# Five more filler products on TensorE in the seam behind each cross attention of a two-layer decoder

### Which function is being tuned?

```python
x = _layernorm(x + _L0_attn_ref(x, ...))                      # causal attention, 16 heads
x = _layernorm(x + _L0_xattn_ref(x, ctx_1024, ctx_1024, ...)) # cross attention with a learned temperature
x = _layernorm(x + _L0_ffn_ref(x, L0_ffn_router_w, ...))      # top 2 of 8 linear experts
x = _layernorm(x + _L1_attn_ref(x, ...))                      # Mamba: convolution, scan over 128 steps, 16 states
x = _layernorm(x + _L1_xattn_ref(ctx_1024, ctx_1024, x, ...)) # cross attention
x = _layernorm(x + _L1_ffn_ref(x, L1_ffn_gate_w, ...))        # top 2 of 8 gated experts plus a shared one
```

```python
logits = x @ router_w.T          # 128 -> 8
probs = jax.nn.softmax(logits, axis=-1)
topk_vals, topk_idx = jax.lax.top_k(probs, K_TOP)
```

### What does the change do?

In `cross_attention`, which both layers use: filler products ahead of the early gate logits (0 before, 2 after), between them and the turn of the last rows (1 before, 2 after), and behind that turn (0 before, 2 after). That is five more in each seam, ten in the program.

```diff
--- before.py
+++ after.py
@@ -1008,11 +1008,13 @@
                         keep_warm(c, pe, bank(6), 12 if half else 3)
 
         def meanwhile():
+            keep_warm(c, pe, bank(6), 2)
             routing.early_logits(pe)
-            keep_warm(c, pe, bank(6), 1)
+            keep_warm(c, pe, bank(6), 2)
 
         keep_warm(c, pe, bank(6), 4)
         turn_rows(c, pe, early_bank, routing.EARLY, meanwhile, y_read=B - 1)
+        keep_warm(c, pe, bank(6), 2)
 
     @block.scalar
     def _(act):
```

### Where does the old version spend its time?

One profiled execution on the slowest core, in us unless ns is written; L12 is line 12 of the kernel. 1 busy time (PEld: TensorE's weight loads), 2 busy tenths in 40 slices (PEclk: granted clock), 3 DMA queues, 4 the chain that ended last, 5 costly groups with the idle time before them and its releaser, 6 DMA issues. The chain is left out here.

```text
span 287.0 us, 4721 instructions; the slowest of 8 cores (279.0 to 287.0 us)
## 1 busy us (share of the span) xinstructions
PE 253.3 (88%) x1666; PEld 176.7 (62%) x1666; DVE 206.9 (72%) x389; ACT 154.6 (54%) x297; POOL 118.6 (41%) x120
## 2 busy tenths in 40 slices
PE   7879999987876887989989999799988979899992
PEld 3666878666742355854766777578866766445461
DVE  0564877779589689654865999889978976556754
ACT  2445565643558249713559896987204663454420
POOL 9022232312259174141312689768814222131331
PEclk9997999999999999986997999799999999799998
DMA  6998100000000000000002526000000000000001
GB/s 155 292 331 269 31 0 3 0 2 0 0 1 2 0 0 3 2 0 2 0 2 82 226 63 242 0 0 3 1 0 0 2 0 2 0 3 0 0 0 37
DMA packets 5894, 12.63 MB, mean 44 GB/s; under 512 B 1744, under 2 KB 3440, under 8 KB 5744
## 3 DMA queue, kind: packets, MB, share of 16 engines
q1 hardware_dynamic: 5872, 12.34, 13.6%
HBM read 11.73 MB, written 0.29 MB: 42 GB/s over the span
## 5 line engine op out<-in xcount | busy, mean ns | idle before, releaser
L1556 POOL TENSOR_TENSOR m_state<-m_state,m_c_wide 128x512 f32<-128x512 f32 x30 | 37.3, 1273 | 8.5 <-DVE m_state L1885 5.4
L1885 DVE TENSOR_TENSOR_SCAN m_state<-m_decay,psum 128x1024 f32<-128x1024 f32 x16 | 36.3, 2281 | 2.8 <-PE psum L1663 1.8
L259 POOL TENSOR_TENSOR probs<-probs,row_inv 128x512 f32<-128x512 f32 x16 | 16.5, 1044 | 48.1 <-DVE row_inv L496 48.0
L1699 PE MATMUL psum<-m_state,w_constants 128*128 128x256 f32 x128 | 32.3, 397 | 0.4 <-DVE m_state L1556 0.4
L101 POOL TENSOR_TENSOR rstd<-var_eps,minus_half 128x1 f32<-128x1 f32 (+1 forms) x18 | 11.0, 610 | 42.2 <-DVE var_eps L94 42.2
L1699 PEld LDWEIGHTS psum<-m_state,w_constants 128*128 128x128 f32 x128 | 24.2, 198 | 4.8 <-DVE m_state L1556 0.8
L66 PE MATMUL psum<-zeros 128*128 128x512 bf16 x89 | 24.2, 400 | 3.1 <-POOL zeros L251 1.3
L1788 ACT ACTIVATE m_decay<-m_delta,m_minus_a 128x254 f32<-128x254 f32 (+1 forms) x56 | 24.8, 524 | 2.9 <-DVE m_state L1885 2.8
L419 ACT ACTIVATE probs<-probs 128x512 f32<-128x512 f32 x16 | 10.1, 630 | 19.6 <-DVE probs L487 19.5
L1041 ACT ACTIVATE x_probsT<-psum 77x512 f32<-77x512 f32 x32 | 17.1, 590 | 3.7 <-PE psum L940 3.7
L940 PE MATMUL psum<-w_constants,x_probs 128*77 128x128 f32 x128 | 17.2, 278 | 1.5 <-ACT x_probs L1032 0.8
(11 more groups left out here) (280 smaller groups left out, 605.8 us busy)
## 6 DMA issues: line engine op xcount, KB each, us to landing
m_c_wide<-m_c_scratch SPq DMA_DIRECT2D x8, 512.0 KB, 5.7
w_gated<-in_gated SPq DMA_DIRECT2D x1, 1936.0 KB, 21.4
w_mamba<-in_mamba SPq DMA_DIRECT2D x1, 1013.0 KB, 17.1
w_cross<-in_cross SPq DMA_DIRECT2D x1, 519.5 KB, 9.6
w_experts<-in_experts SPq DMA_DIRECT2D x1, 516.0 KB, 13.5
w_queries<-in_queries SPq DMA_DIRECT2D x2, 256.0 KB, 4.7
w_keys<-in_keys SPq DMA_DIRECT2D x2, 256.0 KB, 5.1
w_values<-in_values SPq DMA_DIRECT2D x1, 512.0 KB, 7.0
```

The lines of the kernel that those rows point to most:

```text
L259: pool.tensor_tensor(probs[:, q % 4, :, :], probs[:, q % 4, :, :], row_inv[:, q % 4, :].unsqueeze(2).broadcast_to([P, 4, P]), ALU.mult).th ...
L1556: engine.tensor_tensor(part, part, rows, ALU.mult).then_inc(done, 1)
L1699: last = pe.matmul(sum_of(h, unit.block), c.w["ident"], columns, start=False, stop=(k > LAST - 2 * TD and half == 1 and i == len(some) - 1 ...
L1885: dve.tensor_tensor_scan(state[:, k % R, :], decay[:, k % R, :], drive_banks(k), 0.0, ALU.mult, ALU.add).then_inc(scanned, 1)
```

### How long did it take before?

| | |
|---|---|
| median of 3 runs | 288.81 us (287.09 to 316.0) |
| the profiled execution | 288.55 us, span of its slowest core (core 5) 287.0 us |
| busy share of the span on core 5 | TensorE 88%, VectorE 72%, ScalarE 54%, GpSimd 41% |
| filler products (L66) | 89, 24.2 us busy |

### What happened to the run time?

The kernel now needs 1.5% less time.

The kernel with ten more filler products takes 283.64 us in the median of 5 runs (282.66 to 314.63), the kernel before 288.28 us in the median of its 5 runs of the same session (286.77 to 316.0). The ratio is 0.9854 with a 95% interval of 0.9808 to 0.9900: faster, by 1.0 to 1.9%. Medians and ranges in this document are over all runs, and some executions of each kernel were disturbed on one die; the ratios leave those out, so a ratio is not always the quotient of two medians.

A forecast was written before the change was run, and what follows sets the result against it. The slowest core, slowed by TensorE clock falls, was taken to bound the kernel: 287.0 - 3.8 - 0.6 + 0.4 = 283.0 us, plus 1.5 us gives 284.5 us. Half to two thirds of that gain gave 286.2 us, range 284.0 to 289.3.

The forecast's parts named there:

- TensorE's short waits in the seam lie ahead of a falling clock: Seams from cross attention to experts: TensorE idles 0.57 us twice on core 5; after the first seam its clock falls to 0.50.
- A fall costs 1.6 to 3.8 us behind the first seam: From last early-seam logits to first Mamba state read, cores 1, 2, 3 and 5 were said to lose 1.6 to 3.8 us.
- A fall costs 0.6 us at most behind the second seam: Behind the second seam core 5 takes 40.4 us against 39.8 us, so a loss of 0.6 us at most.
- The fillers cost 0.3 to 0.4 us: In each seam the fifth filler, between early logits and last turn, adds up to 0.2 us; 0.3 to 0.4 us in all.
- Half to two thirds of the gain: Whole kernel: about half to two thirds of the full-clock gain expected, giving 286.2 us, as other clock falls stay.
- The sum for a clock held in full: Whole kernel: if fillers held the clock in full, core 5 would end at 283.0 us and the time be 284.5 us.
- The way to the other side, a fall that moves into the Mamba stage: Clock falls as before or later in the Mamba stage; only the added 0.4 us remains, with slowest-core scatter: 289.2 us.

### Why the prediction came out as it did

The main cause of the measured outcome: with five more wide filler products in each seam (the turns and gate logits behind a cross attention) TensorE's granted clock no longer falls behind the two cross attentions, on any core of the profiles. A fall is counted where the mean clock is under 1.00 in the 8 us from the last gate logits of the first seam, or the 6 us from those of the second; each core gives one such stretch a seam. Counted in the profiles, a seam with all five wide fillers was followed by a fall in 0 of 48 stretches (four profiles, of kernels that have them in one seam or in both); with the seam as before on 15 of 32; with five narrow products of 8 columns at the same places on 6 of 16; with only the two ahead of the early logits on 5 of 16; and with the five fillers that the kernel before has there taken out on 16 of 16. The time goes with it, 0.9854 of the time before (0.9808 to 0.9900), and 0.9895 (0.9851 to 0.9939) when repeated in another session.

The Trainium skill, "TensorE: Matmul & The Clock Gate", Part 1, states that the throttled state is the default and that activity releases it, and that the moment of a change depends on how the work falls against a free-running observation. The runs agree with the first: more work in the seam ended the falls (0 of 48), less gave one in every stretch (16 of 16). The second would fit that the same gaps of 0.56 to 0.57 us gave a fall on core 5 and none on core 0, but no run here changes the moment alone.

Step by step:

- **TensorE's short waits in the seam lie ahead of a falling clock.** Right. The two waits of 0.57 us disappeared, and the clock of 0.50 behind became 1.00.
- **A fall costs 1.6 to 3.8 us behind the first seam.** Right but for the upper end. The cores that had taken 35.5 to 37.7 us from the gate logits to the first read of the Mamba state took 33.8 to 33.9 us after. TensorE works without a pause there (4.00 of 4 us busy on core 5), so the fall goes into the path nearly whole. But the 37.7 us of core 5 hold a second fall, at 152 to 160 us in the Mamba stage (clock 0.79), worth about 0.6 us: core 3, with the same fall behind the seam and none later, took 37.1 us. The seam's own price is 1.6 to 3.3 us.
- **A fall costs 0.6 us at most behind the second seam.** Right by the rows of the kernel before. All four cores with a fall there had a tail of 40.4 us and the other four 39.8 us; after the change all have 39.8 or 39.9. TensorE waits 0.45 us for the routing weights anyway, and makes up more later. (With the old fillers taken out, deeper falls, with a mean clock down to 0.56, cost up to 1.5 us there.) But with the second seam alone treated the kernel took 285.29 us, 0.9944 (0.9911 to 0.9976) of the time before, where 0.6 us would be 0.998. That difference is not explained.
- **The fillers cost 0.3 to 0.4 us.** Too much. From the first turn to the next stage's first product the first seam takes 3.28 us in place of 3.18 on core 0, and the second 3.28 in place of 3.27 us. The cost is 0.1 us in all. The second seam hides more of the extra product: the turn of the last rows waited there 0.32 us for its normalised rows before the change, against 0.24 us in the first (cores 0 and 5). The 0.1 us is read on a single core.
- **Half to two thirds of the gain.** This step was too low for the first measurement. The sum for a clock held in full gave 284.5 us; the forecast was set at 286.2 us because some falls were thought to remain. None remained behind the seams in the profiles, and the kernel took 283.64 us, 0.4 us under the low end of the stated range as a median; as the ratio applied to the session's 288.28 us it is 284.1 us, just inside. The falls elsewhere did remain, as forecast: in 176 to 190 us the clock was 0.88 on 4 of 8 cores before and on 3 of 8 after, the slowest among them. But they were no reason to give something back, since core 5's span of 287.0 us, from which the sum was made, already held its own. Part of the surplus is luck. The slowest core after reached the first gate logits 1.7 us earlier than the slowest before, which the fillers, right ahead of that point, can't cause (the arrivals lie between 125.0 and 127.3 us before and 125.3 and 127.6 us after). And the repeated measurement gave 0.9895 (0.9851 to 0.9939), an interval that holds the forecast's 0.991 (286.2 of 288.8 us), where the first did not.
- **The way to the other side, a fall that moves into the Mamba stage.** It did not happen as a rule. From the first read of the state to the second seam's logits the eight cores took 79.8 to 83.1 us before and 79.8 to 82.7 us after. Ahead of that read, between 148 and 160 us, the clock fell on 4 of 24 cores in the profiles with the five fillers in the first seam and on 2 of 40 in the others, at 0.6 us each; that is too few to say whether the fillers move a fall there.

The timed runs say the same in another way. Among the executions that the ratios use, a mean clock under 0.980 over the whole span was seen on 35% of the cores before in one session (56 of 160) and on 26% in another (19 of 72), on 98% in that other session with the old fillers taken out (47 of 48), on 27% with narrow products (15 of 56), on 13% with only the two ahead of the early logits (9 of 72), and on 0% (of 32) and 6% (5 of 80) in the two measurements of the whole change. This mean counts falls in every stage, not those behind the seams alone.

Not settled: whether the two seams simply add. The first alone gave 0.9922 (0.9888 to 0.9955), the second alone 0.9944, the whole 0.9854 in one session and 0.9895 in another; the two alone would multiply to 0.9866, and the intervals overlap. Not settled either: why the second seam alone gained more than its tail. Also not tried: the fillers between or behind alone, and other numbers than two and five.

### What carries over to other kernels?

Where TensorE's clock falls behind a chain of short waits, count the falls per core and price each from the next fixed instruction to the next: a fall cost 1.6 to 3.3 us where TensorE then worked without pause, and 0.6 us where it waited for VectorE anyway. Look for a second fall within the stretch that is priced. Wide zero products inside waits that are there already cost next to nothing (0.1 us for ten). Filling the first of two gaps alone left falls in 5 of 16 stretches, and products of 8 columns left them in 6 of 16. When the metric is the slowest of eight cores, curing a fall that strikes about half of them gains more than its mean per core: 5.0 us on the slowest against 1.1 us in the mean of the eight spans (282.0 to 280.9 us) in the pair of profiles, and 2.1 against 1.4 us as the mean of the repeated measurement's timed executions. What sets the time afterwards is the next thing that differs from core to core.

### What did the runs show of the hardware?

- Gaps far shorter than the stretch of low clock that follows can come ahead of a fall: two of 0.57 us, about 1.7 us apart, were followed by some 3 to 7 us at the lower level (worked out from mean clocks of 0.79 and 0.57 over 8 us). The gaps don't settle it alone: the same timeline gave a fall on core 5 and none on core 0.
- The losses come in steps. Behind the first seam, from the last gate logits to the first read of the Mamba state the kernels that keep the old fillers but not all five new ones show 33.8 to 33.9, 35.5 to 35.6, or 37.1 us, with a mean clock of 1.00, 0.79 or 0.57 over the 8 us from those logits; the one core at 37.7 us has a further fall ahead of that read.
- Products of 8 columns didn't hold the granted clock: it went to 0.79 on a core whose queue held the same number of products as the kernel that never fell behind its seams.
- Falls inside the Mamba stage are not tied to the seams' fillers as far as the profiles show: in 176 to 190 us the clock was 0.88 on 4 of 8 cores before and 3 of 8 after, on cores 1, 2 and 7 both times.
